# A four-layer image network on one core: the image split in pieces inside attention, thirds of q and k on VectorE, last keys first

## What was changed

GpSimd splits image b+1 inside attention b, in four row pieces of five operations each, two operations after the scaling of each of the first ten tiles; im2col follows in two halves, each as soon as its rows are split. The last third of q and k is subtracted by VectorE. In the last row chunk k comes ahead of q; in rounds -1 and 0 both, and v, come in the block after the sum, the last q and the last v in banks of their own. Attention waits for all but the last q, which is wanted from tile 9 on. In rounds -1 and 0 the chunk sums alternate between two banks, and round 0's ring of product banks has two places in place of three. The setup products have two banks in place of three.

```diff
-    return (at + 2, at + 4, at + 6) if s < NSUB - 1 else (at + 1, at + 2, at + 3)
+    return (at + 2, at + 4, at + 6) if s < NSUB - 1 else (at + 1, at + 1 if b <= 0 else at + 3, at + 1)
+LAST_K, LAST_Q = 2 * NSUB - 2, 2 * NSUB - 1
+def is_k(i):
+    return 1 - i % 2 if i >= LAST_K else i % 2
+SPLIT_ROWS = (0, ROWS + 2, 2 * ROWS + 3, 3 * ROWS + 3, HIN)
+SPLITS = 4 * (2 * PARTS - 1)
-DEPTH = {b: 3 if b == 0 else 2 for b in RINGS}
+            if b <= 0 and (kind, i) == ("qk", LAST_Q):
+                return acc[:, CONV_BANK + 1:CONV_BANK + 3, 0:CH]
+            k = RINGS[b].index((kind, i)) % 2
+            return work[:, 2 * k:2 * k + 2, 0:CH]
...
+        def l0_bank(b, s):
+            return L0_BANK if b > 0 or s % 2 == 0 else CONV_BANK
...
         def prep_bank(n):
-            return acc[:, 1 + n % 3, :]
+            return acc[:, 2 + n % 2, :]
...
-                sp.wait_ge(parts_ready, n)
                 if n >= 2:
                     sp.wait_ge(main_mm, STEPS * (n - 1))
-                for k in range(KK):
-                    at = (k // 3) * PITCH + k % 3
-                    sp.dma_start(im_by_tap[n % 2][k], parts[:, :, at:at + HFLAT]).then_inc(im_written, 16)
+                for s in range(2):
+                    sp.wait_ge(split_step, SPLITS * (n - 1) + SPLITS // 2 * (s + 1))
+                    for k in range(KK):
+                        at = (k // 3) * PITCH + k % 3 + 2 * SUB * s
+                        sp.dma_start(im_by_tap[n % 2][k][:, :, 2 * SUB * s:2 * SUB * s + 2 * SUB], parts[:, :, at:at + 2 * SUB])\
+                          .then_inc(im_written, 16)
...
+            def split(n, k):
+                at, i = divmod(k, 2 * PARTS - 1)
+                part, take = divmod(i, 2)
+                rows = slice(SPLIT_ROWS[at], SPLIT_ROWS[at + 1])
...
+                if take:
+                    pool.tensor_tensor(xf[:, rows], xf[:, rows], part_px[part][:, rows], ALU.subtract).then_inc(split_step, 1)
+                else:
+                    pool.tensor_copy(part_px[part][:, rows], xf[:, rows]).then_inc(split_step, 1)
-            split(1)
-            pool.wait_ge(prep_out, prep_jobs - 2 * E)
-            qk_parts(0)
             for b in range(B):
                 for t in range(NT - 1):
                     scale_v(b, t, t % 2)
+                    if b < B - 1:
+                        for k in range(2 * t, min(2 * t + 2, SPLITS)):
+                            split(b + 1, k)
...
-                if b < B - 2:
-                    split(b + 2)
-                if b < B - 1:
-                    qk_parts(b + 1)
...
             def attention(b):
-                pe.wait_ge(qk_done, b * 8 + 8)
-                pe.wait_ge(v_done, b * NSUB + NSUB)
+                pe.wait_ge(qk_done, b * 8 + 7)
+                if b >= 2:
+                    pe.wait_ge(qk_rest, b * 8 + 8)
+                    pe.wait_ge(v_done, b * NSUB + NSUB)
                 for t in range(NT):
+                    if t == 1 and b < 2:
+                        pe.wait_ge(qk_rest, b * 8 + 8)
+                        pe.wait_ge(v_done, b * NSUB + NSUB)
+                    if t == 9:
+                        pe.wait_ge(qk_done, b * 8 + 8)
...
+            def last_third(b, i):
+                dve.wait_ge(qk_h2, 8 * (b + 1) + i + 1)
+                dve.tensor_tensor(parts_of(i), rest[:, i % 2], h2[:, i % 2], ALU.subtract).then_inc(qk_done, 1)
...
-                    if ahead and m in QK_AT[b]:
-                        qk_left(b, QK_AT[b][m])
+                    for i in QK_AT[b][m] if ahead else ():
+                        qk_left(b, i)
+                    for i in QK_AT[b][m - 2] if ahead and m > 1 else ():
+                        if i < LAST_K:
+                            last_third(b, i)
+                    if ahead and LAST_K in QK_AT[b][m]:
+                        last_third(b, LAST_K)
                     if ahead and m in V_AT[b]:
                         values(b, V_AT[b][m])
+                    if ahead and LAST_K in QK_AT[b][m]:
+                        last_third(b, LAST_Q)
```

More of the change, by code:

```diff
@@ L142, in product_blocks @@
     at = chunk_end(b, s)
-    return (at + 2, at + 4, at + 6) if s < NSUB - 1 else (at + 1, at + 2, at + 3)
+    return (at + 2, at + 4, at + 6) if s < NSUB - 1 else (at + 1, at + 1 if b <= 0 else at + 3, at + 1)
 X1_AT = {b: {chunk_end(b, s): s for s in range(NSUB)} for b in range(-1, B - 1)}
-QK_AT = {b: {product_blocks(b, s)[2 * w]: 2 * s + w for s in range(NSUB) for w in range(2)} for b in range(-1, B - 1)}
+QK_AT = {b: {m: [2 * s + w for s in range(NSUB) for w in range(2) if product_blocks(b, s)[2 * w] == m] for m in range(BLOCKS)}
+         for b in range(-1, B - 1)}
 V_AT = {b: {product_blocks(b, s)[1]: s for s in range(NSUB)} for b in range(-1, B - 1)}
@@ L165, in ring_order @@
             items.append(("pw", PLANS[b].pw.index(m)))
-        if ahead and m in QK_AT[b]:
-            items.append(("qk", QK_AT[b][m]))
-        if ahead and m in V_AT[b]:
+        if ahead:
+            items += [("qk", i) for i in QK_AT[b][m] if not (b <= 0 and i == LAST_Q)]
+        if ahead and m in V_AT[b] and not (b <= 0 and V_AT[b][m] == NSUB - 1):
             items.append(("v", V_AT[b][m]))
@@ L306, in build @@
         first_split, first_parts = sem("first_split"), sem("first_parts")
-        x_in, split_step, parts_ready, im_written = sem("x_in"), sem("split_step"), sem("parts_ready"), sem("im_written")
+        x_in, split_step, im_written = sem("x_in"), sem("split_step"), sem("im_written")
         tile_in = [sem(f"tile_in{s}") for s in range(SLOTS)]
@@ L388, in ring_banks @@
         def ring_banks(b, kind, i):
-            k = RINGS[b].index((kind, i)) % DEPTH[b]
-            return (work[:, 2 * k:2 * k + 2] if k < 2 else acc[:, CONV_BANK:CONV_BANK + 2])[:, :, 0:CH]
+            if b <= 0 and (kind, i) == ("qk", LAST_Q):
+                return acc[:, CONV_BANK + 1:CONV_BANK + 3, 0:CH]
+            k = RINGS[b].index((kind, i)) % 2
+            return work[:, 2 * k:2 * k + 2, 0:CH]
         def ring_free(b, kind, i):
-            at = RINGS[b].index((kind, i)) - DEPTH[b]
+            if b <= 0 and (kind, i) in (("qk", LAST_Q), ("v", NSUB - 1)):
+                return
+            at = RINGS[b].index((kind, i)) - 2
             if at < 0:
@@ L410, in v_bank, with parts_of @@
         def v_bank(b, s):
-            k = RINGS[b].index(("v", s)) % DEPTH[b]
-            return work[:, 2 * k] if k < 2 else acc[:, CONV_BANK]
+            if b <= 0 and s == NSUB - 1:
+                return acc[:, L0_BANK]
+            return work[:, 2 * (RINGS[b].index(("v", s)) % 2)]
         def energy_bank(place, u):
             return (NE * place + u) % WBANKS
+        def parts_of(i):
+            return (k9 if is_k(i) else q9)[:].rearrange("r (h s) n -> r s h n", h=2)[:, i // 2]
+        def l0_bank(b, s):
+            return L0_BANK if b > 0 or s % 2 == 0 else CONV_BANK
         def tiny_bank(b):
@@ L482, in load_tiles @@
                     if n > 0 and l == 0:
-                        sp.wait_ge(im_written, n * 16 * KK)
+                        sp.wait_ge(im_written, n * 32 * KK)
                     if at >= SLOTS:
@@ L531, in _ @@
                 if b < B - 2:
-                    sp.wait_ge(parts_ready, b + 1)
+                    sp.wait_ge(split_step, SPLITS * (b + 1))
                     load_x(b + 2)
@@ L585, in _ @@
             pool.wait_ge(zeros_built, 10)
[L587 to L613, removed]
             def scale_v(b, t, odd, rows=P):
@@ L619, in scale_v @@
                 if t == 0:
-                    pool.wait_ge(v_done, NSUB * (b + 1))
+                    pool.wait_ge(v_done, NSUB * b + NSUB - 1)
+                if t == 9:
+                    pool.wait_ge(v_done, NSUB * b + NSUB)
                 if t >= 2:
@@ L626, in scale_v @@
                     pool.tensor_tensor(v_scaled[0:rows, odd, lo:hi], vt, f, ALU.mult).then_inc(v_ready, 1)
-            split(1)
-            pool.wait_ge(prep_out, prep_jobs - 2 * E)
-            qk_parts(0)
+            def split(n, k):
+                at, i = divmod(k, 2 * PARTS - 1)
+                part, take = divmod(i, 2)
+                rows = slice(SPLIT_ROWS[at], SPLIT_ROWS[at + 1])
+                if k == 0:
+                    pool.wait_ge(x_in, n * 32)
+                    if n == 1:
+                        for s in range(2):
+                            pool.wait_ge(im_first[s], 16 * KK)
+                    else:
+                        pool.wait_ge(im_written, (n - 1) * 32 * KK)
+                if i > 0:
+                    pool.wait_ge(split_step, SPLITS * (n - 1) + k)
+                if take:
+                    pool.tensor_tensor(xf[:, rows], xf[:, rows], part_px[part][:, rows], ALU.subtract).then_inc(split_step, 1)
+                else:
+                    pool.tensor_copy(part_px[part][:, rows], xf[:, rows]).then_inc(split_step, 1)
             for b in range(B):
@@ L658, in first_part @@
             def first_part(b, i):
```

(32 more changed lines are left out.)

## The computation

```python
# layer 0: 3x3 convolution with signs as weights; sums of 16 products are rounded and clipped
psum = einsum('blnt,ntc->blnc', patches(x), sign(W))            # 36 groups of 16 in 576
acc = clip(round(psum / 16), -16, 15).sum(over groups)
x = wrap_to_8_bits(acc) * 16 * mean(abs(W))
# layer 1: attention over all 3136 pixels
q, k, v = wq @ x + bq, wk @ x + bk, wv @ x + bv                 # 8, 8 and 64 channels
x = gamma * (v @ softmax(q.T @ k)) + x
# layer 2: depthwise 3x3, ReLU, channel cut, 1x1, ReLU, cut
# layer 3: 2 of 8 experts (3x3 conv, SiLU, 1x1) + shared 1x1 + x
```

## Where the time went without the edit

| | us |
|---|---|
| median of 3 runs | 1112.74 (1111.87 to 1112.84) |
| profiled execution, own time | 1113.33 |
| its span in the trace | 1111.6 |
| busy: TensorE | 961.8 (87%) |
| busy: ScalarE | 814.9 (73%) |
| busy: VectorE | 802.3 (72%) |
| busy: GpSimd | 199.0 (18%) |
| round -1, attention 0, round 0, attention 1 begin at | 0, 148.3, 265, 372.5 |
| round 1, attention 2, round 2, attention 3, round 3 begin at | 490, 619, 735, 868, 984 |

### Its profile

How to read it: one execution, slowest core, us unless ns; L and a number is a source line. 1 busy time by engine, 2 the same in 40 slices (tenths; PEclk the granted TensorE clock), 3 DMA queues, 4 the chain that set the end, 5 groups by cost and what they waited for, 6 DMA issues and landing times.

```text
span 1111.6 us, 20398 instructions
## 1 busy us (share of the span) xinstructions
PE 961.8 (87%) x7128; PEld 402.5 (36%) x7128; DVE 802.3 (72%) x1974; ACT 814.9 (73%) x1971; POOL 199.0 (18%) x277
## 2 busy tenths in 40 slices
PE   0677679998776799999889899989889899999998
PEld 0335323333333233344344233345344233334333
DVE  6457569998867699989555799958555799965200
ACT  0565779997777699987676799977776899953211
POOL 0023122225011122250111122210011122210000
PEclk9988879998879699999999899999999899999999
DMA  7993980001449930013430793013430500002400
GB/s 241 294 312 81 340 228 1 2 1 52 128 110 236 362 78 1 2 32 106 110 93 9 167 366 85 2 41 97 111 91 8 128 1 1 1 2 45 105 13 17
DMA packets 87028, 113.98 MB, mean 103 GB/s; under 512 B 7998, under 2 KB 72782, under 8 KB 86926
## 3 DMA queue, kind: packets, MB, share of 16 engines
q1 hardware_dynamic: 84464, 109.79, 34.3%
q10 hardware_dynamic: 2462, 2.89, 0.8%
HBM read 51.12 MB, written 48.11 MB: 89 GB/s over the span
## 4 chain that ended last, share of the span: by engine, by line
PE 26%; ACT 25%; issue 10%; DVE 5%; POOL 0%; DVEq 0%; ACTq 0%; POOLq 0%
ACT probs L679 19%; PE acc L988 12%; PE work L827 3%; PE acc L894 2%; PE acc L982 2%; PE acc L1004 2%; DVE rounded L1208 2%; ACT rounded L656 2%; PE acc L839 1%; PE work L883 1%; ACT factor L684 1%; DVE probs L1257 1%; PE work L853 1%; ACT probs L663 1%; PE work L940 1%
## 5 line engine op out<-in xcount | busy, mean ns | idle before, releaser
L679 ACT ACTIVATE probs<-work,neg_max 128x448 f32<-128x448 f32 (+1 forms) x700 | 434.6, 648 | 13.9 <-DVE neg_max L1224 13.9
L1224 DVE TENSOR_REDUCE neg_max<-work 128x1 f32<-128x448 f32 (+1 forms) x700 | 393.5, 617 | 14.0 <-PE work L883 13.9
L894 PE MATMUL acc<-probs,rounded 128*64 128x448 f32 (+3 forms) x1600 | 335.3, 501 | 2.4 <-POOL rounded L626 2.2
L656 ACT ACTIVATE rounded<-work 128x784 int16<-128x784 f32 x263 | 207.7, 821 | 100.8 <-PE work L827 96.0
L883 PE MATMUL work<-k,q 96*64 96x448 bf16 x1372 | 250.4, 384 | 25.1 <-POOL k L612 9.8
L1208 DVE TENSOR_SCALAR rounded<-rounded 128x784 bf16<-128x784 int16 x288 | 142.2, 504 | 116.8 <-ACT rounded L656 115.7
L827 PE MATMUL work<-front,w_lhs 96*64 96x392 bf16 x1052 | 143.3, 361 | 48.3 <-DVE probs L1257 17.0
L883 PEld LDWEIGHTS work<-k,q 96*64 96x64 bf16 x1372 | 78.6, 109 | 290.8 <-ACT probs L679 272.6
L626 POOL TENSOR_TENSOR rounded<-v_bias,v_factor 128x256 f32<-128x256 f32 (+1 forms) x200 | 108.1, 561 | 368.4 <-DVE v_factor L1241 333.7
L679 ACT ACTIVATION_READ_ACCUMULATOR probs<-work,neg_max 128x1 f32 (+1 forms) x700 | 154.4, 221 | 0.0
L988 PE MATMUL acc<-x_hv,chosen 128*64 128x392 f32 x768 | 153.3, 498 | 0.7 <-DVE x_pad L1284 0.6
(11 more groups left out here) (195 smaller groups left out, 705.6 us busy)
## 6 DMA issues: line engine op xcount, KB each, us to landing
front<-im2col SPq DMA_DIRECT2D x288, 152.2 KB, 2.9
im2col<-parts SPq DMA_DIRECT2D x27, 1218.0 KB, 17.9
im2col<-parts SPq DMA_DIRECT2D x18, 609.0 KB, 7.8
x_hv<-x SPq DMA_DIRECT2D x24, 406.0 KB, 8.1
front<-x SPq DMA_DIRECT2D x8, 406.0 KB, 8.8
out<-shared SPq DMA_DIRECT2D x32, 98.0 KB, 2.2
xf<-in_x SPq DMA_DIRECT2D x6, 406.0 KB, 15.9
x_hv<-in_L_conv_w ACTq DMA_DIRECT2D x1, 2304.0 KB, 15.3
```

The source lines that it names most:

```text
L656: act.activation(rounded[:, m % RING], ring_banks(b, "main", m), ACT.Copy).then_inc(round_done, 1)
L679: act.activation(probs[0:rows, odd, u], work[0:rows, energy_bank(t % TURN, u), 0:KEYS], ACT.Exp, bias=neg_max[0:rows, odd, u:u + 1], accum ...
L894: mm = pe.matmul(acc[C * h:C * h + C, s, 0:n], v_scaled[0:rows, odd, u, :], probs[0:rows, odd, u, at:at + n], start=(t == 0), stop=(t == N ...
L1224: dve.tensor_reduce(neg_max[0:rows, t % 2, u:u + 1], work[0:rows, energy_bank(t % TURN, u), 0:KEYS], AX.X, ALU.max, negate=True).then_inc( ...
```

## Forecast, written ahead of the run

Rounds were taken as bound by a step passing TensorE, ScalarE, VectorE's clip and back, attention by ScalarE's exponentials. Terms -8 -6 -5 -2 +3 +2 = -16 us gave 1096.7 us, range 1087 to 1107.

## Timing with the edit

Faster: a run takes 1.2% less time than it did.

The changed kernel takes 1099.16 us in the median of four runs (1098.72 to 1100.77), against 1112.58 us for the kernel before on the same chip: a ratio of 0.9883, 95% interval 0.9866 to 0.9900. That is 13.4 us less; forecast were 16. The changed kernel was run once more in a later comparison, beside fresh runs of the kernel before: 0.9872 (0.9849 to 0.9895).

The account below looks back on a forecast made before the run.

Parts of the forecast that it names:

- The split holding the clips in round -1 costs 8 us: Round -1: seven clips needing 2 us took some 13 beside GpSimd's image split; removing that was counted as 8 us less.
- The split in round 0 costs 6 us: Opening of round 0: five clips took 7.89 us beside GpSimd's split; removing that was counted as another 6 us less.
- Two places in place of three in round 0's ring of product banks cost 2 us: Round 0: having two product banks in the ring in place of three was counted as 2 us more.
- 32 subtractions on VectorE cost 3 us, net: VectorE: 32 subtractions, about 1 us each, replace clip holds of 0.5 us; net 15 us work, some 3 us on the path.
- Earlier attentions after rounds -1 and 0, 2.5 us each: Tail of rounds -1 and 0: keys first and VectorE's subtractions let the first maximum begin 2.5 us earlier, twice.
- The alternating sum bank, 1 us in each of rounds -1 and 0: Rounds -1 and 0: alternating the bank of the chunk sums gives about 1 us in each.
- The split is free in attention, and round 1 gains nothing by losing it: Attention: two split pieces, about 1.5 us, fit GpSimd's 3.42 us idle per tile; round 1 without the split: 0 us.
- the collision: Rounds -1 and 0: GpSimd's split slows VectorE's clips; removing it was counted as 8 us and 6 us less.
- The way to be slower that the forecast named, VectorE on the path in all rounds: All rounds: VectorE's 15 us count fully, stalls give only 5, ring costs 4: about 1120 us; slower had chance 0.07.

## Review

### Why the prediction came out near, and which of its steps failed

The forecast was 1096.7 us; measured were 1099.16, or 13.4 us less than before where 16 were forecast. The main cause of the gain is the one that it named: GpSimd's split of an image no longer runs beside VectorE's clips. With only the split moved into attention the kernel took 0.9933 of the time before (7.4 us less); with only the split put back, the changed kernel took 8.1 us more (9.3 beside its second measurement). The clips show the mechanism: with only the split moved their mean falls from 504 to 429 ns. The further fall to 360 ns in the changed kernel is not the split's: it comes with the last thirds of q and k, which GpSimd no longer subtracts.

Point by point:

- *The split holding the clips in round -1 costs 8 us.* Somewhat high. With the split alone moved round -1 was 5.7 us shorter; with it put back it was 5.2 to 7.8 us longer, by which of the changed kernel's two profiles it is set against. These are single profiles, and the changed kernel's own two differ by 2.6 us in round -1.
- *The split in round 0 costs 6 us.* At most that, and only where round 0's ring has three places: with the split alone moved round 0 was 5.5 us shorter in one profile. Both rounds together gave 11.2 us there, but the runs gave 7.4, so the forecast's 14 us for the two were about twice the measured gain. In the changed kernel round 0's four row chunks together gained 0.1 us.
- *Two places in place of three in round 0's ring of product banks cost 2 us.* This step failed most; the forecast gave no row for it. The changed kernel with three places took 1092.5 us beside 1097.9: 5 us, though it had to give up the alternating sum bank of round 0 for the third place. In the kernel with the split alone moved, two places cost 6.9 us. With the stall away, TensorE often waits for ScalarE to empty one of two places: in the changed kernel's round 0 its weight loads wait 29 times for a rounding, 14.8 us in all, and with three places 14 times, 5.4 us. With these pauses its granted clock is lower too: 0.78 in round 0's row chunks of the changed kernel, 0.88 with three places. The Trainium skill states it so ("TensorE: Matmul & The Clock Gate", section "What's actually happening"): the low rate is the default, and activity lifts it. The trace agrees: with the split alone moved and three places the same 564 matmuls were busy for 63.5 us at a granted clock of 0.87, and with two places, and more waits, for 72.9 us at 0.78.
- *32 subtractions on VectorE cost 3 us, net.* Wrong in sign. With the first six thirds of each round back on GpSimd the kernel took 4.0 to 5.2 us more, the intervals overlapping a little or just touching. One term of it was mis-sized: the forecast took the clips to be held for 0.5 us by a third of GpSimd's, and it was 0.80 us (the clips took 121.1 us with 24 thirds on GpSimd and 101.8 without). At 0.96 us for a subtraction that leaves VectorE some 4 us of work more for the 24, where the forecast's rate gives 11. That less time came of more work is then a matter of where a hold falls: a third of 1.67 us on GpSimd turned a clip of 0.35 us into one of 1.30 us, ahead of other work in VectorE's queue, while the subtraction stands at a place of the program's choosing. That is argued and not shown. Of the gain 1.8 us is seen, 0.9 us in each of rounds 1 and 2; the rest was not placed.
- *Earlier attentions after rounds -1 and 0, 2.5 us each.* Somewhat better: from the last row chunk to the first maximum it took 3.5 and 3.0 us less (2.7 and 3.0 in the second profile). Part of it is that VectorE's subtraction takes 0.96 us where GpSimd's took 1.66. In rounds 1 and 2, where the forecast put nothing, the same stretch is longer, 15.5 us in place of 14.7, and stays so with the split or the first six thirds put back; the new order of k, q and v is what is left, and was not tried alone.
- *The alternating sum bank, 1 us in each of rounds -1 and 0.* Not isolated. It did remove waits: over the whole program TensorE's sums waited 14.7 us for VectorE's wrap of a chunk before, and wait 3.3 us in the changed kernel. In round -1 the second to fourth row chunks took 5.2 us less. With the split alone moved they took 44.3 us, so it is not the split's doing; 39.8 us in the changed kernel's second profile, at a granted clock of 0.88 and not 1.00, say that part of it is scatter.
- *The setup products' two banks in place of three* stood in no term. The first row chunk of round -1 comes after 61.9 to 63.3 us in the five profiles with two banks, and after 61.0 to 61.4 in the three with three. That two banks cost this 1 to 2 us was not isolated.
- *The split is free in attention, and round 1 gains nothing by losing it.* Right: three attentions with split pieces took 0.9 us more together, and with the split alone moved round 1 took 125.9 us as before. The -0.3 us of rounds 1 and 2 together in the changed kernel hide two effects in each: 0.9 us less by the thirds, and the 0.8 us more at the end.

So the total came out near by luck in part. Two misses had opposite signs, the ring (3 us worse) and the thirds (7 to 8 us better), and the collision gave 7 to 9 us in all where 14 were counted. The single effects do not add up exactly, since they hide one another: with two ring places, putting the split back delays round 0's first row chunk by 1.5 us; with three, taking it away brought 3.8.

The way to be slower that the forecast named, VectorE on the path in all rounds, did not occur.

### What to carry to other kernels

Look at the mean duration of one short instruction, not at its engine's busy share: here a clip of 360 ns showed as 504 ns because some were held, and the engine that ran beside the long ones named the holder. Where two changes shorten the same instruction, take one of them away before either gets the credit: here each had half. In this kernel GpSimd's split cost next to nothing in the stretches where VectorE mostly reduces from PSUM (0.9 us in three attentions), and 7 to 9 us beside the clips. And when a stall is taken away, price the next limit as it will be afterwards: the third ring place was worth 6.9 us with the stall gone, nearly all that its removal had given.

### What the runs showed of the hardware that was not expected

- VectorE's operations are not all held beside GpSimd's split. Held were the clip (one 16-bit input in SBUF; 0.36 us alone, 1.26 and 2.81 us in two that ran beside the split) and the subtraction of two SBUF tensors (2.66 us against 0.96). Not held were the maxima from PSUM (a mean of 616 ns in the kernel with split pieces in attention, 617 ns in the one without) and the residual, which adds a PSUM and an SBUF tensor: 1.56 us in the kernel before, with GpSimd's split under way, and 1.56 us after, without it. The Trainium skill states a rule for it ("SBUF — State Buffer", section "Who interferes with whom"): VectorE and GpSimd share a pair of ports, which an instruction holds for its whole length, and VectorE needs it in two-port modes or with two SBUF inputs. The subtraction, the maxima and the residual agree; the clip does if it runs in a two-port mode, which no row names.
- Run by run, one kernel's times scatter by up to 8.6 us, and the slowest runs have the lower granted clocks: the changed kernel in its second measurement took 1094.9 us in a run with a mean clock of 0.955 and 1103.5 in one with 0.939; the kernel with the split alone moved took 1099.2 us at 0.953 and 1107.6 at 0.944. In the changed kernel's two profiles, from the second to the third row chunk of round 0 (window view, the first profile, then the second):

```profile
303.40:329.70 26.30, 18.69 (x164) 8.74 (x162) 16.27 (x40) 20.55 (x29) 0.00 (x0) 0.94 0.40 111
```

```profile
306.10:334.70 28.60, 22.57 (x168) 9.56 (x164) 16.37 (x41) 20.73 (x29) 0.00 (x0) 0.76 0.36 101
```

VectorE and ScalarE are busy for the same time in both; TensorE for 3.9 us more at a granted clock of 0.76 in place of 0.94, and the stretch is 2.3 us longer. Effects of 2 us in rounds -1 and 0 can therefore not be read from one profile.
